# Wq, Wk and Wv loaded with two neighbouring input rows per partition, and x and ctx transposed as even and odd columns

### What is the reference?

```python
B, S, D, H, HD = 16, 256, 256, 16, 64        # x, ctx: (16, 256, 256)
# Wq, Wk, Wv: (H, D, HD); Wo: (H * HD, D)
z = layernorm(x)
q = einsum('bsd,hde->bhse', z,   Wq)
k = einsum('bsd,hde->bhse', ctx, Wk)
v = einsum('bsd,hde->bhse', ctx, Wv)
attn = softmax(where(tril, q @ k.T / sqrt(HD), -1e30))
x = x + tanh(g_xattn) * (concat_heads(attn @ v) @ Wo)
# then, per batch: a router picks 128 of 256 rows of layernorm(x); these go through
# rmsnorm, a 16-head causal attention, rmsnorm and a gated feed-forward with 682 hidden columns,
# and are put back in their rows:
x = x + tanh(g_ffn) * routed_block(layernorm(x))
```

### Which lines change?

The weight w of one head is 256 rows (input columns of the product) of 64 floats. Before, partition p takes rows p and 128 + p, which are two runs of 64 floats, 256 bytes each, by two transfers per piece, one for each chunk c. After, partition p takes rows 2p and 2p + 1, which lie next to each other: one run of 128 floats, 512 bytes, and the two transfers of a piece split its heads instead. Chunk 0 of the weights is now the even input rows and chunk 1 the odd ones, so the transposes of x and ctx read every second column of a row (a step of 8 bytes) to make the same two chunks. In `raw_head` a piece now lies as head, chunk, column, and the copies that make the high and low parts read it with that order undone, in runs of 64 floats. The output weights, the order of the instructions and their number on the compute engines are unchanged.

```diff
@@ -188,7 +188,7 @@
 
 
         def heads(w, dst, lo, n):
-            return (w[lo:lo + n].rearrange("h (c p) e -> p c h e", p=P), dst[:, :, :, lo * HD:(lo + n) * HD])
+            return (w[lo:lo + n].rearrange("h (p c) e -> p h c e", p=P), dst[:, :, :, lo * HD:(lo + n) * HD])
 
         def out_rows(half):
             return (Wo[half * 512:(half + 1) * 512, :].rearrange("(c p) d -> p c d", p=P), woX[:, :, half * 4:half * 4 + 4, :])
@@ -200,8 +200,14 @@
         NRAW = len(head_raw)
 
         def raw_copy(n):
-            c = head_raw[n][0].shape[1]
-            return raw_head[:, raw_cols[n]:raw_cols[n + 1]].rearrange("p (c n) -> p c n", c=c)
+            r = raw_head[:, raw_cols[n]:raw_cols[n + 1]]
+            if n < NRAW - 2:
+                return r.rearrange("p (h c e) -> p c h e", c=NC, e=HD)
+            return r.rearrange("p (c n) -> p c n", c=HP // 2)
+
+        def raw_dst(n, a):
+            d = head_raw[n][1][:, a]
+            return d.rearrange("p c (h e) -> p c h e", e=HD) if n < NRAW - 2 else d
 
 
 
@@ -317,11 +323,14 @@
 
             load(0)
             def load_raw(n):
-                src, dst = head_raw[n][0], raw_copy(n)
+                src = head_raw[n][0]
                 if len(src.shape) == 4:
-                    for c in range(NC):
-                        eng.dma_start(dst[:, c].rearrange("p (h e) -> p h e", e=HD), src[:, c]).then_inc(raw_sem[n], 16)
+                    h = src.shape[1] // 2
+                    dst = raw_head[:, raw_cols[n]:raw_cols[n + 1]].rearrange("p (h w) -> p h w", w=NC * HD)
+                    for k in (0, h):
+                        eng.dma_start(dst[:, k:k + h], src[:, k:k + h].rearrange("p h c e -> p h (c e)")).then_inc(raw_sem[n], 16)
                 else:
+                    dst = raw_copy(n)
                     for c in range(0, HP // 2, 2):
                         eng.dma_start(dst[:, c:c + 2], src[:, c:c + 2]).then_inc(raw_sem[n], 16)
 
@@ -532,7 +541,7 @@
                 need(eng, f_x1, 2, b, -1)
                 for c in range(NC):
                     for t in range(NT):
-                        mm = eng.transpose(bkW[:, c * S + t * P:c * S + t * P + P], xin[:, t, c * P:(c + 1) * P], ident[:, :])
+                        mm = eng.transpose(bkW[:, c * S + t * P:c * S + t * P + P], xin[:, t, :].rearrange("p (n c) -> p c n", c=NC)[:, c, :], ident[:, :])
                 mm.then_inc(zt_p, 1)
 
             def prep_Tc(b):
@@ -544,7 +553,7 @@
                     eng.wait_ge(id1, 1)
                 for c in range(NC):
                     for t in range(NT):
-                        mm = eng.transpose(c_bank(b)[:, c * S + t * P:c * S + t * P + P], cin[:, t, c * P:(c + 1) * P], ident[:, :])
+                        mm = eng.transpose(c_bank(b)[:, c * S + t * P:c * S + t * P + P], cin[:, t, :].rearrange("p (n c) -> p c n", c=NC)[:, c, :], ident[:, :])
                 mm.then_inc(ct_p, 1)
 
             def proj(b, p):
@@ -1086,9 +1095,8 @@
                 eng.activation(dst, src, ACT.Copy).then_inc(done, 1)
 
             def raw_hi(n):
-                dst = head_raw[n][1]
                 eng.wait_ge(raw_sem[n], 32)
-                high(dst[:, 0], raw_copy(n), wh)
+                high(raw_dst(n, 0), raw_copy(n), wh)
 
             def prep_hi_x(b):
                 eng.wait_ge(zt_p, b + 1)
@@ -1605,9 +1613,8 @@
                                              op0=ALU.mult, op1=ALU.subtract).then_inc(ul, 1)
 
             def raw_lo(n):
-                dst = head_raw[n][1]
                 eng.wait_ge(wh, n + 1)
-                low(dst[:, 1], raw_copy(n), dst[:, 0], wl)
+                low(raw_dst(n, 1), raw_copy(n), raw_dst(n, 0), wl)
 
             prep_stats(0)
             center_x()
```

### Where does the old version spend its time?

One profiled execution on the slowest core, in us unless ns is written; L12 is line 12 of the kernel. 1 busy time (PEld: TensorE's weight loads), 2 busy tenths in 40 slices (PEclk: granted clock), 3 DMA queues, 4 the chain that ended last, 5 costly groups with the idle time before them and its releaser, 6 DMA issues.

```text
span 986.1 us, 24107 instructions
## 1 busy us (share of the span) xinstructions
PE 970.0 (98%) x8599; PEld 867.8 (88%) x8599; DVE 672.3 (68%) x2825; ACT 636.4 (65%) x2179; POOL 419.5 (43%) x766
## 2 busy tenths in 40 slices
PE   7999999999999999999999999999999999999998
PEld 6778898998989898898899889889988989988897
DVE  5866677666777666767766677666677776667663
ACT  5666757567585666848466675756757576585743
POOL 3415445343453544345344344534435444443421
PEclk9999999999999999999999999999999999999999
DMA  8220100101010010101001010010101001000000
GB/s 230 101 62 1 34 1 2 44 2 44 2 44 1 2 45 1 45 1 33 13 2 45 1 45 1 6 40 1 45 1 44 2 1 44 1 23 1 13 1 23
DMA packets 34886, 25.80 MB, mean 26 GB/s; under 512 B 14588, under 2 KB 34512, under 8 KB 34768
## 3 DMA queue, kind: packets, MB, share of 16 engines
q1 hardware_dynamic: 34768, 24.26, 8.2%
HBM read 20.06 MB, written 4.19 MB: 25 GB/s over the span
## 4 chain that ended last, share of the span: by engine, by line
PE 93%; DVE 3%; ACT 2%; POOL 1%; issue 1%; DMA 0%; POOLq 0%; ACTq 0%; DVEq 0%
PE bkQK L514 18%; PE bkW L514 18%; PE bkS L602 10%; PE bkS L514 9%; PE bkO L639 6%; PE bkA L514 4%; PE bkS L751 3%; PE bkO L616 3%; PE bkO L626 3%; PE bkO L617 3%; PE bkO L641 3%; PE bkS L742 2%; PE bkQK L525 2%; PE bkA L761 2%; PE bkS L728 2%; PE bkA L796 1%
## 5 line engine op out<-in xcount | busy, mean ns | idle before, releaser
L427 POOL TENSOR_SCALAR pm<-pm,ri 128x256 f32<-128x256 f32 (+1 forms) x512 | 211.2, 431 | 369.8 <-DVE ri L1441 368.3
L1110 ACT ACTIVATE pm<-pm,mn 128x256 f32<-128x256 f32 (+1 forms) x512 | 225.7, 444 | 53.5 <-DVE mn L1436 53.5
L1436 DVE CUSTOM_DVE_ANT_0 pm<-bkS,mask 128x256 f32<-128x256 f32 (+1 forms) x512 | 149.4, 352 | 15.7 <-PE bkS L602 15.7
L514 PE MATMUL bkQK<-zX,wqX 128*128 128x256 f32 x768 | 120.9, 293 | 0.8 <-DVE zX L1403 0.8
L1086 ACT ACTIVATE p0F<-bkO 128x512 f32<-128x512 f32 x128 | 75.8, 592 | 64.4 <-PE bkO L617 64.4
L602 PE MATMUL bkS<-qkF 64*128 64x256 f32 (+1 forms) x1024 | 111.9, 344 | 1.8 <-DVE qkF L1425 0.8
L514 PE MATMUL bkQK<-cX,wkX 128*128 128x256 f32 x768 | 112.7, 283 | 0.0
L602 PEld LDWEIGHTS bkS<-qkF 64*128 64x128 f32 x1024 | 88.8, 186 | 23.2 <-issue 16.6
L514 PEld LDWEIGHTS bkQK<-zX,wqX 128*128 128x128 f32 x768 | 100.3, 189 | 7.3 <-issue 2.8
L514 PE MATMUL bkW<-wvX,cX 128*128 128x512 f32 x384 | 104.4, 407 | 0.1
L514 PE MATMUL bkW<-woX,oX 128*128 128x256 f32 x768 | 101.7, 285 | 0.0
(11 more groups left out here) (194 smaller groups left out, 1905.7 us busy)
## 6 DMA issues: line engine op xcount, KB each, us to landing
xin<-in_x SPq DMA_DIRECT2D x16, 256.0 KB, 3.0
cin<-in_ctx SPq DMA_DIRECT2D x16, 256.0 KB, 3.5
x<-in_x SPq DMA_DIRECT2D x16, 256.0 KB, 3.7
out<-stage SPq DMA_DIRECT2D x16, 256.0 KB, 2.2
stage<-in_L_ffn_W SPq DMA_DIRECT2D x2, 640.0 KB
raw<-in_L_xattn_Wv SPq DMA_DIRECT2D x4, 256.0 KB, 4.1
raw<-in_L_xattn_Wo SPq DMA_DIRECT2D x4, 256.0 KB, 5.3
stage<-in_L_ffn_W_qkv SPq DMA_DIRECT2D x1, 768.0 KB, 5.7
```

The lines of the kernel that those rows point to most:

```text
L427: eng.tensor_scalar(blk[:, o:o + w], blk[:, o:o + w], ri[:, p % 2, j:j + 1], 1.0, ALU.mult, ALU.mult).then_inc(nm, 1)
L514: mm = eng.matmul(dst, lhs(a), rhs(c), start=(start and k == 0), stop=(stop and k == n - 1))
L1110: eng.activation(blk[:, o:o + w], blk[:, o:o + w], ACT.Exp, bias=mn[:, p % 2, j:j + 1], scale=-1.0, accum_out=sm[:, p % 2, j:j + 1]).then_ ...
L1436: eng.tensor_tensor_reduce(blk[:, o:o + w], src, mask[:, 2 * P - w:2 * P], 1.0, 3e38, ALU.add, ALU.min, mn[:, p % 2, j:j + 1]).then_inc(sm ...
```

### What were the times without the change?

| | |
|---|---|
| time, median of 3 runs | 987.89 us (987.88 to 988.11) |
| profiled execution | 987.83 us, span of its trace 986.1 us |
| TensorE (PE) busy | 970.0 us, 98% of the span |
| VectorE (DVE), ScalarE (ACT), GpSimd (POOL) busy | 672.3, 636.4, 419.5 us |
| chain that ended last | PE 93%, DVE 3%, ACT 2%, POOL 1%, issue 1%, DMA 0% |
| DMA packets | 34886 for 25.80 MB, 14588 of them under 512 B |
| granted TensorE clock | full in every one of the 40 slices |

### What was expected?

The prediction took TensorE to set the time from batch 1 on. Start-up, high and low copies and steady-state transposes summed as 0 + 0 + 0, giving 987.9 us, with a range of 986.6 to 989.8 us.

### Did it help?

Change in run time: +0.14%.

The kernel after the change took 989.57 us (median of 19 runs, 989.12 to 989.77), the kernel before 988.11 us beside it (19 runs, 987.88 to 988.54): ratio 1.0014, 95% interval 1.0007 to 1.002. The kernel is slower by about 1.46 us. The interval lies above 1, and it ends at the bound of 0.2%.

A forecast was written before the change was run, and what follows sets the result against it.

The forecast's parts named there:

- What bounds the kernel: From batch 1 on TensorE sets the time; between 190 and 860 us it waited once, for 0.3 us.
- The start-up is worth nothing: Before batch 1: weights landing earlier are read no earlier, since ScalarE's copies show no wait for them; gain 0.
- The stepped transposes keep their durations: Steady state, 8 transposes per batch with input stepping 8 bytes: still 273 ns each, with a 141 ns weight load; 0.
- The other side: Strided reading lengthens each of 128 transposes by its 141 ns load again, adding 18 us, ending at 1006 us; slower 0.13.
- the bound of "the same": A tenth of the 18 us feared for 128 strided transposes, 1.8 us; within 0.2% had chance 0.82.
- the likeliest case: Whole kernel: time within 0.2% of before, 987.9 us, chance 0.82.

### Why was the prediction nearly right, and which term it missed?

**What bounds the kernel: right.** The forecast was that from batch 1 on only TensorE's own instructions could move the time. Between 190 and 860 us TensorE waited once, for 0.3 us, before and after. So 11 ns more on each of 128 transposes, 1.4 us, found nothing idle to hide in.

**The start-up is worth nothing: right, and shown.** The runs of 512 bytes did speed up the transfers: from 10 to 20 us the core moved 272 GB/s in place of 199 (251 in a second trace with the new loads, 195 in a second one with the old), and the last transfer of the values' weights had landed at 18.1 us in place of 21.5, with 28742 packets in all in place of 34886. The Trainium skill's DMA: Bandwidth & Descriptors, in its Specifications, gives 512 bytes as the least transfer for full rate. These rates agree in direction, though the stretch holds other transfers too; the least size was not tried. But in the old kernel ScalarE read each piece of these weights after it had landed, so nothing was waiting for them to come sooner. The first product that uses them began at 9.07 us in both kernels, and TensorE reached the same product of batch 1 at 71.57 us before and 71.55 after. With the new loads and copies but contiguous transposes, the kernel took 987.84 us beside 988.11 (ratio 1.0, 0.9991 to 1.0009), and that product of batch 1 began at 71.36 us. The copies of ScalarE and VectorE that read the new order, in runs of 64 floats, kept their durations (medians of 1056 and 1205 ns for the values' pieces in both).

**The stepped transposes keep their durations: wrong, and this is the cause of the slowdown.** The forecast summed them to 0. Behind each of the 128 transposes of x and ctx the next matmul now starts about 11 ns later than before (120 ns in place of 109 from one transpose to the next), because its stationary operand is read with a step of 8 bytes: its weight load takes 208 ns in place of 141. A group of four took 0.48 us in place of 0.44, and 32 groups make 1.3 us; the span of the trace grew by 1.3 us and the median time by 1.46. With the stepped transposes alone in the old kernel it took 989.3 us beside 988.11 (ratio 1.0013, 1.0005 to 1.0022). The forecast's error was to carry the old durations over to another access pattern: no row of the old profile had a transpose that reads x or ctx with a step.

**The other side had the right mechanism and the wrong size.** It named longer strided reads with nothing idle to hide them, and priced them at the old load again, 141 ns each and 18 us in all. The load did grow, by 67 ns, but loads overlap each other and the matmuls (a load of 208 ns stands in a stream of one every 120 ns), so of those 67 ns only 11 appeared in the spacing. A tenth of the 18 us, 1.8 us, was named as the bound of "the same", not as a price; that the cost of 1.46 us fell just below it is luck. (0.2% of 987.9 is 2.0 us.) What counts is how far apart the instructions start, not how long each is recorded.

**What the outcome was.** 987.9 us was forecast for the likeliest case, 989.57 came, inside the range of 986.6 to 989.8 near its upper end. Of the 1.67 us between them, about 0.2 us are the old kernel itself, whose median over 19 runs was 988.11 in place of the 987.89 over 3, and 1.46 us are the term that was put at 0. A change within 0.2% was the likeliest of the three; the ratio of 1.0014 is such a change, with an interval that reaches up to 1.002. That it stayed within 0.2% was luck in part: the argument for it was that the transposes cost nothing more, and they did cost more.

### What carries over to other kernels?

Before counting on faster transfers, look at what their first reader was waiting for: if its rows show no wait ended by a DMA, halving its packets buys nothing, as here, where 6144 packets fewer left the start-up as it was. A new layout is paid for at every place that reads it: here one load at the start put a step into 128 transposes on the engine that sets the time. In such a stream, price a longer weight load by the distance between starts (0.48 us for four in place of 0.44), and put a step, where one is needed, at matmuls that already stand 120 ns apart: with the stationary operand of the output projection's 768 matmuls of 256 columns read at a step of 8 bytes, the kernel took 988.07 us beside 987.8, a difference within the noise. Larger distances alone are no surety: the value projections, 232 ns apart on average, still lost 1.05 us, most of it where two of their loads follow each other directly.

### What did the runs show of the hardware that was not expected?

- With the old loads, a step in the stationary float32 operand of the 128 transposes of x and ctx cost nearly the same at 8 and at 16 bytes: weight loads of 209 and 210 ns beside 141 ns contiguous, four transposes in 0.48 us both times, and kernels of 989.3 and 989.21 us. The Trainium skill's Advanced Engine Details and Errata, under SBUF Cachelines, has lines of 16 bytes, with full speed as long as a line is hit at least twice. By that rule a step of 8 bytes would be free and one of 16 would not; the runs here show both at nearly one price, and the measurement decides for this kind of load.
- In the output projection the loads already stood behind matmuls of 256 columns, 120 ns apart; there the step added 3 ns to the recorded load (192 to 195 ns) and nothing that could be measured to the time. In the value projections, behind 512 columns, it cost 1.05 us over 384 matmuls (ratio 1.0012, 1.0003 to 1.0021), most of it where the first two loads of a group follow each other: 323.9 ns in place of 314.5 to the second start. A closest distance of about 118 to 120 ns for stepped loads in a stream fits all of this, though single starts of 109 to 117 ns occur; what causes it stays open, as does the rest of the value projections' cost, about 4 ns per group.
- Faster transfers in total did not mean that each piece landed sooner. From issue to landing the values' transfers took 4.8 us in place of 4.1 (median of four), and ScalarE waited 0.78 us for the first piece. With the same loads and contiguous transposes they took 4.4 us, and ScalarE began that piece at 8.67 us without a wait, so part of the difference varies from one execution to the next. What lengthens them was not tried. The wait lay off the chain.
